# One of seven weight blocks of each unit resident in SBUF instead of two, six streamed

## The chip, the cores and the metric

The kernel runs on one core of one Trainium2 chip. The metric is device time in microseconds (us) of one execution, the median of several runs. Lower is better.

## What is computed

A gated feed-forward layer with a conditional norm, on 64 batches of 128 tokens (T = 128, D = 512, FF = 2048, all float32):

```
scale = cond @ norm_w.T + 1.0
ms = jnp.mean(x * x, axis=-1, keepdims=True)
h = x * (scale[:, None, :] * jax.lax.rsqrt(ms + EPS))
u = h @ up_w.T
val, gate = jnp.split(u, 2, axis=-1)
h = val * jax.nn.gelu(gate, approximate=False)
hq = act_quant(h)        # rounded to 8 bits, one scale per token
wq = weight_quant(down_w)  # rounded to -1, 0, 1
y = hq @ wq.T
return y + x
```

## The kernel before

**Tiling.** The 64 batches are worked in G = 16 groups of 4 batches (512 tokens each). The 2048 features are worked in NU = 8 units of 256 value and 256 gate features. So there are 128 unit passes, numbered n = 8g + u. After the units of group g come the down projection of group g - 1 (64 matmuls of 512 columns, with two sets of four small transposes between them), then the units of group g + 1.

**A unit.** The up projection of a unit is a 2x2 block product done by Strassen's scheme in seven products. Each product takes one weight block (V1, V2, T2, T3, T1, T4, G2) and one operand of the activations (A11, A12, S2, S3, S1, A22, S4). Both are split into a high and a low float16 part, so each product is 12 matmuls of 256 columns (`product`, line 1252). In a steady unit the order on TensorE (PE) is V1, V2, T2, T3, T1, T4, G2. The first product writes the unit's bank of PSUM and is signalled by `p1_ready`, the last one by `p3_ready`.

**Where the weight blocks lie.** A block is 1024 float16 values per partition, which is 2 KB on each of the 128 partitions and 256 KB in all. `RESIDENT` of the seven blocks of each of the 8 units stay in SBUF for the whole run, in `wres`. The other `STREAM = 7 - RESIDENT` lie in `wwin`, a window of two slots, one for even units and one for odd ones. Blocks with an index below `RESIDENT` are resident: with `RESIDENT = 2` these are V1 and V2.

**Preparing.** During group 0 the blocks are made on the chip: PE transposes them, ScalarE (ACT) writes the high half (`weight_high`, line 628), VectorE (DVE) the low half (`weight_low`, line 894). For each unit, `store_weights` (line 364) then writes its window slot to `ws_scratch` in DRAM. From the third unit on, `weight_high` for a block in the window waits until the store of two units earlier has landed (`ws_stored`).

**Streaming.** From group 1 on, each unit's blocks in the window are read back with one DMA, issued from SyncE's queue (SP) by `load_weights` (line 357). Its only wait is `p3_ready`: the load for unit n + 1 goes into the slot of unit n - 1, so it is issued when unit n - 1 is done, which is when unit n begins. PE waits for it with `ws_loaded`, before the first product that reads the window. Before the change this is the third product, T2.

**What else stands in SP's queue.** SP issues in program order, and a wait at its head holds all that is behind it. In each group from 2 to 14, after the load that is issued in unit 4 (the one for unit 5), SP issues `turn_sums` (line 348). This is a DMA transpose of operand sums for the next group. It waits for GpSimd's (POOL's) last subtraction of that tile (line 533, `lo_ready`), which follows ACT's and DVE's work in unit 4. Behind it stand `load_x` (four DMAs, `xin` at line 320 and `sc` at line 326), and only then the load for unit 6. At the end of a group stand further transposes, `load_x`, the eight stores of the output (line 371) and then the load for unit 1 of the next group. Group 1 has the same order with some more DMAs for `down_w`; group 15 prepares nothing and has no `turn_sums`.

Of the kernel before, what the change touches and what calls it, by code (L numbers as in the profile page):

```python
# [34 lines left out]
V1, V2, T2, T3, T1, T4, G2 = range(7)  # L35

W_ORDER = (V1, V2, T3, T1, T2, T4, G2)
RESIDENT = 2


def bass_bitlinear_glu_kernel(
# [18 lines left out]
    HT = T // 2  # L60
    STREAM = 7 - RESIDENT
    BLK = 1024
# [9 lines left out]
    with ExitStack() as ctx:  # L72
        def sb(name, shape, dt):
            return ctx.enter_context(nc.sbuf_tensor(name, shape, dt))

        def sem(name):
            return ctx.enter_context(nc.semaphore(name))

        wres = sb("wres", [P, NU * RESIDENT * BLK], F16)
        wwin = sb("wwin", [P, 2 * STREAM * BLK], F16)  # L80
# [86 lines left out]
        ws_loaded = [sem("ws_loaded0"), sem("ws_loaded1")]  # L167
# [85 lines left out]
        def wblock(u, b):  # L253
            if b < RESIDENT:
                return wres[:, (u * RESIDENT + b) * BLK:(u * RESIDENT + b + 1) * BLK]
            at = (u % 2) * STREAM + b - RESIDENT
            return wwin[:, at * BLK:(at + 1) * BLK]
# [4 lines left out]
        def wtile(u, b, part, jj, c):  # L262
            at = part * 512 + (jj * 2 + c) * P
            return wblock(u, b)[:, at:at + P]
# [311 lines left out]
        def _(act):  # L576
# [45 lines left out]
            def weight_high(c, i):  # L622
                act.wait_ge(wT_ready, 7 * c + i + 1)
                b = W_ORDER[i]
                if b >= RESIDENT and c >= 2:
                    act.wait_ge(p3_ready, c - 1)
# [597 lines left out]
        def _(pe):  # L1224
# [3 lines left out]
            def turn_weights(c, i):  # L1228
                b = W_ORDER[i]
                if i < 2:  # L1230
                    pe.wait_ge(wval_scaled, c + 1)
                elif b == G2:
                    pe.wait_ge(wgate_scaled, c + 1)
                else:
                    pe.wait_ge(t_made, 4 * c + i - 1)
                s = 7 * c + i
                if s > 3:
                    pe.wait_ge(wlo_ready, s - 3)
                src = wsource(c, b)
                for jj in range(2):  # L1240
                    for k in range(2):
                        at = (jj * 2 + k) * P
                        last = turn(wt_ps[s % 4][:, at:at + P], src[:, jj, k * P:(k + 1) * P], ident[:, :])
                last.then_inc(wT_ready, 1)

            def product(ps, u, w, a, par, fresh):

                for jj in range(2):
                    for k in range(2):
                        for w_part, a_part in ((0, 0), (0, 1), (1, 0)):  # L1250
                            first = jj == 0 and k == 0 and w_part == 0 and a_part == 0
                            last = pe.matmul(ps[:, jj * TH:(jj + 1) * TH], wtile(u, w, w_part, jj, k),  # L1252
                                             hT[:, par, a, a_part, k, :], start=fresh and first,
                                             stop=jj == 1 and k == 1 and w_part == 1, skip_group_check=True)
                return last

            def ready_operand(g, a):

                if g == 0 and a < S3:
                    pe.wait_ge(lo0_ready, a + 1)  # L1260
                elif g == 0 and a in (S3, S2):
                    pe.wait_ge(los0_ready, (S3, S2).index(a) + 1)
                elif g == 0:
                    pe.wait_ge(losp0_ready, (S1, S4).index(a) + 1)
                elif a < S3:
                    pe.wait_ge(a_turned, 32 * g)
                else:
                    pe.wait_ge(s_turned, 32 * g)

            def ready_block(c, b):  # L1270
                pe.wait_ge(wlo_ready, 7 * c + W_ORDER.index(b) + 1)

            def turns(u, k):

                if u == 0:
                    return (((0, 4),), ((0, 5),), ((0, 6),), ((1, 0),), ((1, 1),), ((1, 2),), ((1, 3), (1, 4)))[k]
                if u == 1:
                    return (((1, 5),), ((1, 6),), ((2, 0),), ((2, 1),), ((2, 2),), ((2, 3),),
                            ((2, 4), (2, 5), (2, 6)))[k]
                return ((u + 1, k),) if u + 1 < NU else ()  # L1280

            def unit(g, u, par, preparing=False, special=False):
                n = g * NU + u
                ps = f_ps[u % 2]

                def turn_behind(k):
                    if preparing:
                        for c, i in turns(u, k):
                            turn_weights(c, i)

                if n > 1:
                    pe.wait_ge(gelu1_ready, n - 1)
                if u == 0:
                    ready_operand(g, A11)
                if preparing:
                    ready_block(u, V1)
                product(ps, u, V1, A11, par, True).then_inc(p1_ready, 1)
                turn_behind(0)

                if n > 0:  # L1300
                    pe.wait_ge(val1_ready, n)
                if u == 0:
                    ready_operand(g, A12)
                if preparing:
                    ready_block(u, V2)
                product(v_ps, u, V2, A12, par, True).then_inc(p2_ready, 1)
                turn_behind(1)

                def sixth():
                    if u == 0:  # L1310
                        ready_operand(g, S2)
                    if preparing:
                        ready_block(u, T2)
                    else:
                        pe.wait_ge(ws_loaded[u % 2], 16 * (4 * g - 4 + u // 2 + 1))
                    pe.wait_ge(p1_copied, n + 1)
                    product(ps, u, T2, S2, par, False).then_inc(p6_ready, 1)

                def seventh():
                    if n > 0:  # L1320
                        pe.wait_ge(val2_ready, n)
                    if u == 0:
                        ready_operand(g, S3)
                    if preparing:
                        ready_block(u, T3)
                    product(g_ps, u, T3, S3, par, True).then_inc(p7_ready, 1)

                if n == 0:
                    seventh()
                    turn_behind(2)  # L1330
                    sixth()
                    turn_behind(3)
                else:
                    sixth()
                    if special and u == 0:
                        turn_max(0)
                    turn_behind(2)
                    seventh()
                    if special and u == 0:
                        pe.wait_ge(asum1_ready, 1)  # L1340
                        pe.matmul(down_ps[0][:, 0:1], ones[:, :], asum1[:, :], start=True,
                                  stop=True).then_inc(wsum_ready, 1)
                    turn_behind(3)

                if u == 0:
                    ready_operand(g, S1)
                if preparing:
                    ready_block(u, T1)
                pe.wait_ge(u2_copied, n + 1)
                product(ps, u, T1, S1, par, False).then_inc(p5_ready, 1)  # L1350
                if special and u == 0:
                    spread_scales(0)
                turn_behind(4)

                if u == 0:
                    ready_operand(g, A22)
                if preparing:
                    ready_block(u, T4)
                pe.wait_ge(p7_copied, n + 1)
                product(g_ps, u, T4, A22, par, False).then_inc(p4_ready, 1)  # L1360
                turn_behind(5)

                if u == 0:
                    ready_operand(g, S4)
                if preparing:
                    ready_block(u, G2)
                pe.wait_ge(gate2_ready, n + 1)
                product(ps, u, G2, S4, par, False).then_inc(p3_ready, 1)
                turn_behind(6)

            def turn_max(g):
                pe.wait_ge(max_ready, g + 1)
                for i in range(TG):
                    last = turn(stat_ps[:, i * P:(i + 1) * P], runmax2[:, i // 2, 0, (i % 2) * P:(i % 2 + 1) * P],
                                ident[:, :])
                last.then_inc(maxT_ready, 1)
# [54 lines left out]
            for u in range(NU):  # L1431
                unit(0, u, 0, preparing=True)
# [66 lines left out]
```

## Time and profile before

| | |
|---|---|
| median of 3 runs | 1510.76 us (1506.55 to 1515.14) |
| the profiled execution, device time | 1509.19 us |
| its span, first to last instruction | 1507.1 us |
| TensorE busy | 97% of the span |
| VectorE / ScalarE / GpSimd busy | 66% / 47% / 22% |
| DMA engines, mean busy share by queue q1 | 59.6% |
| mean granted TensorE clock | 0.991 |

The profile is of one execution. The 2.1 us between its device time and its span lie before the first and after the last instruction. PE stands for the matmuls, PEld for the loading of stationary operands, which overlaps them. SPq is SyncE's queue, where DMAs are issued. The granted clock is told as a share of 2.4 GHz: 1.00 is the upper of its two levels, 0.50 the lower one (1.2 GHz).

### The profile page before, as it was taken

Reading aid. Unit: us, or ns where it says so; the run is one execution under the profiler, and the core shown is the slowest. Engines: PE = TensorE matmul, PEld = TensorE weight load, DVE = VectorE, ACT = ScalarE, POOL = GpSimd, SP = SyncE. Lnnn points to the kernel's source line nnn. Section 1 sums busy time; section 2 is a strip of 40 time slices with the busy share of each in tenths; the row PEclk is TensorE's granted clock in tenths of the full one; section 3 lists DMA queues with packets and bytes.
Section 4 is the critical chain, followed back from the end, with each engine's and each line's share of the span. In section 5 each row is a group of like instructions: output and inputs, shape, how many; then the busy total and the mean of one; then the engine's idle time right before and its main releaser. Section 6 shows DMA issues by size and latency. Waiting matters only on the chain.

```text
span 1507.1 us, 30633 instructions
## 1 busy us (share of the span) xinstructions
PE 1457.1 (97%) x12164; PEld 1199.5 (80%) x12164; DVE 1000.4 (66%) x1349; ACT 707.5 (47%) x1158; POOL 328.2 (22%) x388
## 2 busy tenths in 40 slices
PE   6887899999999999999999999999999999999997
PEld 4776787878878787887878788787878878787883
DVE  6775675766766676665666667576766757676566
ACT  6776563434535343453535445353544535354342
POOL 4674012121211222121222211122221112222000
PEclk9998999999999999999999999999999999999999
DMA  5575696656565655656556565755556676555623
GB/s 156 188 259 164 221 219 185 175 166 208 165 196 186 177 169 173 200 176 201 185 148 186 161 213 181 205 186 144 184 164 213 184 198 194 144 182 166 192 106 84
DMA packets 175540, 271.42 MB, mean 180 GB/s; under 512 B 125248, under 2 KB 125824, under 8 KB 158400
## 3 DMA queue, kind: packets, MB, share of 16 engines
q1 hardware_dynamic: 175424, 269.69, 59.6%
q8 instruction: 96, 1.57, 0.4%
q14 instruction: 20, 0.16, 0.0%
HBM read 212.63 MB, written 27.39 MB: 159 GB/s over the span
## 4 chain that ended last, share of the span: by engine, by line
PE 45%; issue 41%; POOL 11%; DVE 1%; DMA 1%; SPq 0%; ACT 0%; POOLq 0%; DVEq 0%; ACTq 0%
PE banks L1252 36%; PE banks L1393 7%; POOL xs L533 2%; POOL ssum L525 1%; POOL stage L491 1%; POOL ssum L527 1%; PE banks L1226 1%; POOL ssum L517 1%; POOL rstd L484 1%; POOL xs L523 1%; POOL tmpw L498 1%; POOL tmpw L508 1%; POOL stage L502 1%; DMA wwin<-ws_scratch 1%; POOL tmpw L505 1%
## 5 line engine op out<-in xcount | busy, mean ns | idle before, releaser
L1252 PE MATMUL banks<-hT,wwin 128*128 128x256 f16 x7680 | 868.8, 273 | 27.2 <-ACT ta L634 11.3
L1252 PEld LDWEIGHTS banks<-hT,wwin 128*128 128x128 f16 x7680 | 750.8, 98 | 121.6 <-DVE wwin L894 12.0
L1252 PE MATMUL banks<-hT,wres 128*128 128x256 f16 x3072 | 358.7, 273 | 0.1
L1252 PEld LDWEIGHTS banks<-hT,wres 128*128 128x128 f16 x3072 | 301.0, 98 | 38.7 <-issue 0.5
L915 DVE TENSOR_TENSOR tcd<-banks,tcd 128x512 f32<-128x512 f32 x128 | 88.5, 691 | 217.9 <-PE banks L1252 217.9
L1393 PE MATMUL banks<-tern,q 128*128 128x512 bf16 x960 | 214.5, 379 | 0.0
L945 DVE TENSOR_TENSOR runmax<-tcd,runmax 128x1024 f32<-128x1024 f32 x112 | 140.2, 1252 | 99.7 <-ACT tcd L660 99.7
L634 ACT COPY ta<-banks 128x512 f32<-128x512 f32 x128 | 74.9, 586 | 217.8 <-PE banks L1252 217.8
L1393 PEld LDWEIGHTS banks<-tern,q 128*128 128x128 bf16 x960 | 93.9, 98 | 103.3
L669 ACT ACTIVATE tcd<-tcd,unscale 128x512 f32<-128x512 f32 x128 | 92.5, 722 | 134.5 <-DVE tcd L915 132.9
L954 DVE TENSOR_TENSOR h<-h,banks 128x1024 f32<-128x1024 f32 x128 | 154.8, 1211 | 0.0
L677 ACT ACTIVATE tcd<-banks,unscale 128x512 f32<-128x512 f32 x128 | 88.0, 688 | 139.0 <-PE banks L1252 138.4
L660 ACT ACTIVATE tcd<-h 128x1024 f32<-128x1024 f32 x112 | 118.6, 1059 | 28.2 <-DVE h L935 28.2
L640 ACT COPY tb<-banks 128x512 f32<-128x512 f32 x128 | 74.5, 582 | 105.4 <-PE banks L1252 105.3
L665 ACT COPY tcd<-banks 128x512 f32<-128x512 f32 x128 | 74.9, 585 | 98.9 <-PE banks L1252 89.9
L478 POOL TENSOR_TENSOR msq<-ssq,rms_consts 128x2 f32<-128x2 f32 x32 | 6.2, 195 | 504.2 <-ACT ssum L582 504.2
L929 DVE SCALAR_TENSOR_TENSOR h<-tb,unscale,tcd 128x512 f32<-128x512 f32 x128 | 103.6, 810 | 17.2 <-DVE tb L920 1.0
L935 DVE SCALAR_TENSOR_TENSOR h<-ta,unscale,tcd 128x512 f32<-128x512 f32 x128 | 104.4, 815 | 4.7 <-ACT tcd L677 0.9
L533 POOL TENSOR_TENSOR xs<-ssum,xs 128x512 f16<-128x512 f32 x60 | 70.6, 1196 | 157.9 <-ACT xs L603 157.9
L910 DVE TENSOR_TENSOR ta<-banks,ta 128x512 f32<-128x512 f32 x128 | 87.7, 685 | 24.9 <-ACT runmax L657 13.5
L987 DVE SCALAR_TENSOR_TENSOR xres<-banks,ctok,xres 128x512 f32<-128x512 f32 x64 | 47.7, 749 | 78.8 <-PE banks L1393 74.9
L920 DVE TENSOR_TENSOR tb<-banks,tb 128x512 f32<-128x512 f32 x128 | 87.7, 685 | 10.8 <-PE banks L1252 10.8
(120 smaller groups left out, 853.6 us busy)
## 6 DMA issues: line engine op xcount, KB each, us to landing
wwin<-ws_scratch SPq DMA_DIRECT2D x120, 1280.0 KB, 5.7
xres<-in_x_dram SPq DMA_DIRECT2D x68, 256.0 KB, 7.1
out_dram<-xres SPq DMA_DIRECT2D x128, 128.0 KB, 2.4
xin<-in_x_dram SPq DMA_DIRECT2D x60, 256.0 KB, 4.1
ws_scratch<-wwin SPq DMA_DIRECT2D x8, 1280.0 KB, 5.4
stage<-in_L_cond_up_w_dram SPq DMA_DIRECT2D x16, 512.0 KB, 4.6
sc<-scale_scratch SPq DMA_DIRECT2D x60, 128.0 KB, 3.8
q<-in_L_cond_down_w_dram SPq DMA_DIRECT2D x2, 1024.0 KB, 7.6
```

The costliest lines, as they stand in the source:

```text
L533: pool.tensor_tensor(xs[:, 2 * i:2 * i + 2, 1, :], ssum[:, 2 * i:2 * i + 2, :], xs[:, 2 * i:2 * i + 2, 0, :], ALU.subtract).then_inc(lo_re ...
L660: act.activation(dst, src, ACT.Abs).then_inc(abs_ready, 1)
L669: act.activation(tc, tc, ACT.Gelu, scale=unscale[:, u, 1:2]).then_inc(gelu2_ready, 1)
L677: act.activation(td, f_ps[u % 2], ACT.Gelu, scale=unscale[:, u, 1:2]).then_inc(gelu1_ready, 1)
L910: dve.tensor_tensor(t, v_ps, t, ALU.add).then_inc(val1_ready, 1)
L915: dve.tensor_tensor(tc, f_ps[u % 2], tc, ALU.add).then_inc(gate2_ready, 1)
L929: dve.scalar_tensor_tensor(out=h_half(u, 1), in0=two(tb[:, :]), scalar=unscale[:, u, 0:1], in1=two(tc), op0=ALU.mult, op1=ALU.mult).then_i ...
L935: dve.scalar_tensor_tensor(out=h_half(u, 0), in0=two(ta[:, u % 2, :]), scalar=unscale[:, u, 0:1], in1=two(td), op0=ALU.mult, op1=ALU.mult) ...
L945: dve.tensor_tensor(rm, tcd[:, :, :], rm, ALU.max).then_inc(maxstep, 1)
L954: dve.tensor_tensor(two(h_pair(u)), two(h_pair(u)), stat_ps.unsqueeze(1).to_broadcast([P, 2, NT]), ALU.mult).then_inc(hscaled, 1)
L1252: last = pe.matmul(ps[:, jj * TH:(jj + 1) * TH], wtile(u, w, w_part, jj, k), hT[:, par, a, a_part, k, :], start=fresh and first, stop=jj = ...
L1393: last = pe.matmul(down_ps[i % 2], q[:, k * NT + i * P:k * NT + (i + 1) * P], tern[:, k * D:(k + 1) * D], start=k == 0, stop=k == NF - 1)
```

## The change

`RESIDENT` goes from 2 to 1. Only V1 stays in `wres`; V2 moves to the window. This follows from it:

- `wres` shrinks from 32 KB to 16 KB per partition, `wwin` grows from 20 KB to 24 KB.
- Each load of line 357 and each store of line 364 moves 128 rows of 12 KB instead of 10 KB: 1536 KB instead of 1280 KB.
- PE's wait for `ws_loaded` moves from the third product (T2) to the second (V2).
- In group 0, `weight_high` of V2 gets the waits of a window block (`p3_ready`, `ws_stored`).

```diff
-RESIDENT = 2
+RESIDENT = 1
...
                 if preparing:
                     ready_block(u, V2)
+                else:
+                    pe.wait_ge(ws_loaded[u % 2], 16 * (4 * g - 4 + u // 2 + 1))
                 product(v_ps, u, V2, A12, par, True).then_inc(p2_ready, 1)
...
                     if preparing:
                         ready_block(u, T2)
-                    else:
-                        pe.wait_ge(ws_loaded[u % 2], 16 * (4 * g - 4 + u // 2 + 1))
                     pe.wait_ge(p1_copied, n + 1)
```

PE's order in a steady unit before, with the first matmul of each product and what it waits for. The two rows of `wres` are V1 and V2, the row after them is T2:

```order
L1252 MATMUL banks<-hT,wres 128x256 [waits gelu1_ready]
L1252 MATMUL banks<-hT,wres 128x256 x11
L1252 MATMUL banks<-hT,wres 128x256 [waits val1_ready]
L1252 MATMUL banks<-hT,wres 128x256 x11
L1252 MATMUL banks<-hT,wwin 128x256 [waits p1_copied,ws_loaded0]
L1252 MATMUL banks<-hT,wwin 128x256 x11
```

The same six rows of the changed kernel:

```order
L1252 MATMUL banks<-hT,wres 128x256 [waits gelu1_ready]
L1252 MATMUL banks<-hT,wres 128x256 x11
L1252 MATMUL banks<-hT,wwin 128x256 [waits ws_loaded0,val1_ready]
L1252 MATMUL banks<-hT,wwin 128x256 x11
L1252 MATMUL banks<-hT,wwin 128x256 [waits p1_copied]
L1252 MATMUL banks<-hT,wwin 128x256 x11
```

The wait for the streamed weights now stands one product earlier. The order of the products and their number are as they were.

SP's queue in a steady group before, from the loads issued in units 2 and 3 to the one that stands behind `load_x`:

```order
L357 DMA wwin<-ws_scratch 128x5120 [waits p3_ready] x2
L342 DMA_TRANSPOSE hT<-xs 128x12x128 [waits lo_ready,p3_ready]
L357 DMA wwin<-ws_scratch 128x5120 [waits p3_ready]
L348 DMA_TRANSPOSE hT<-xs 128x16x128 [waits lo_ready]
L320 DMA xin<-in_x_dram 64x2x512 [waits lo_ready]
L320 DMA xin<-in_x_dram 64x2x512
L326 DMA sc<-scale_scratch 64x512 x2
L357 DMA wwin<-ws_scratch 128x5120 [waits p3_ready] x3
```

The same stretch of the changed kernel:

```order
L357 DMA wwin<-ws_scratch 128x6144 [waits p3_ready] x2
L342 DMA_TRANSPOSE hT<-xs 128x12x128 [waits lo_ready,p3_ready]
L357 DMA wwin<-ws_scratch 128x6144 [waits p3_ready]
L348 DMA_TRANSPOSE hT<-xs 128x16x128 [waits lo_ready]
L320 DMA xin<-in_x_dram 64x2x512 [waits lo_ready]
L320 DMA xin<-in_x_dram 64x2x512
L326 DMA sc<-scale_scratch 64x512 x2
L357 DMA wwin<-ws_scratch 128x6144 [waits p3_ready] x3
```

Nothing moved in this queue. Each load has 6144 values per partition instead of 5120.

## Rows read from the trace of the kernel before

**Rows 1.** The page, busy time, share of the span and instructions of each engine.
```profile
PE 1457.1 (97%) x12164; PEld 1199.5 (80%) x12164; DVE 1000.4 (66%) x1349; ACT 707.5 (47%) x1158; POOL 328.2 (22%) x388
```

**Rows 2.** The waits, whole span: engine, line, releaser; us in total, times, longest.
```profile
PE banks L1252 <- DMA wwin<-ws_scratch: 8.0, 5, 5.4
PEld banks L1252 <- DMA wwin<-ws_scratch: 5.1, 9, 1.7
```

**Rows 3.** The chain that ended last, in order of time: start us, us, what.
```profile
824.32 1.16 POOL xs L533
...
838.13 15.89 PE banks L1252 x144
...
868.71 73.36 PE banks L1252 x672
```

**Rows 4.** The page, DMA issues: KB each, median us from issue to landing.
```profile
wwin<-ws_scratch SPq DMA_DIRECT2D x120, 1280.0 KB, 5.7
```

**Rows 5.** Timeline of SP, group 8: start us, us, engine, line, operation.
```profile
816.69 0.33 SPq L357 DMA_DIRECT2D wwin<-ws_scratch  x1
825.50 1.32 SPq L348 DMA_TRANSPOSE hT<-xs  x1
826.86 1.98 SPq L320 DMA_DIRECT2D xin<-in_x_dram  x2
828.88 1.24 SPq L326 DMA_DIRECT2D sc<-scale_scratch  x2
830.17 15.03 SPq L357 DMA_DIRECT2D wwin<-ws_scratch  x3
```

**Rows 6.** Timeline of PE, group 8, units 5 and 6: V1 and V2.
```profile
825.66 2.78 PE L1252 MATMUL banks<-hT,wres 128*128 128x256 f16 x24
834.83 2.78 PE L1252 MATMUL banks<-hT,wres 128*128 128x256 f16 x24
```

**Rows 7.** DMA issues, unit 6's load alone, groups 2, 7 and 8.
```profile
wwin<-ws_scratch SPq DMA_DIRECT2D x1, 1280.0 KB, 6.1
...
wwin<-ws_scratch SPq DMA_DIRECT2D x1, 1280.0 KB, 8.5
...
wwin<-ws_scratch SPq DMA_DIRECT2D x1, 1280.0 KB, 7.9
```

**Rows 8.** Timeline, unit 6 of group 2 (SP, PE) and of group 7 (PE).
```profile
298.72 5.18 SPq L357 DMA_DIRECT2D wwin<-ws_scratch  x2
...
306.00 6.71 PE L1252 MATMUL banks<-hT,wwin 128*128 128x256 f16 x60
...
745.23 2.78 PE L1252 MATMUL banks<-hT,wres 128*128 128x256 f16 x24
749.40 6.72 PE L1252 MATMUL banks<-hT,wwin 128*128 128x256 f16 x60 [1.39 <-DMA wwin<-ws_scratch]
```

**Rows 9.** DMA view of the stretch 799.40 to 802.60, inside one undisturbed load.
```profile
DMA packets 113, 1.16 MB, mean 362 GB/s; under 512 B 0, under 2 KB 0, under 8 KB 0
```

**Rows 10.** Timeline, group 9: SP's loads for units 1 and 2, and PE's unit 1.
```profile
872.34 5.88 SPq L357 DMA_DIRECT2D wwin<-ws_scratch  x2
...
877.71 2.78 PE L1252 MATMUL banks<-hT,wres 128*128 128x256 f16 x24
```

**Rows 11.** Timeline of PE, group 1, unit 0.
```profile
147.95 2.78 PE L1252 MATMUL banks<-hT,wres 128*128 128x256 f16 x24
156.10 2.72 PE L1252 MATMUL banks<-hT,wwin 128*128 128x256 f16 x12 [5.36 <-DMA wwin<-ws_scratch]
```

**Rows 12.** Stretches: us, busy (count) of PE, PEld, DVE, ACT, POOL; PEclk, DMA share, GB/s.
```profile
153.00:160.00 7.00, 3.90 (x19) 3.08 (x20) 2.88 (x5) 1.30 (x3) 0.00 (x0) 0.51 0.98 412
...
747.00:750.00 3.00, 1.61 (x16) 1.21 (x14) 2.10 (x3) 2.61 (x6) 0.20 (x2) 1.00 0.97 375
```

**Rows 13.** Group 0, unit 1's store: timeline of SP and ACT, DMA issue.
```profile
47.79 0.34 SPq L364 DMA_DIRECT2D ws_scratch<-wwin  x1
...
ws_scratch<-wwin SPq DMA_DIRECT2D x1, 1280.0 KB, 8.5
...
61.56 1.05 ACT L628 CAST wres<-banks 128x512 f16<-128x512 f32 x2
```

## Prediction

> **What bounds the kernel now.** I read the shares first: PE is busy 97% of the span, the next engine 66% [rows 1]. Then the chain that ended last: from 838 us on it is PE alone, with 672 matmuls of a group's units in 73.36 us and nothing between them [rows 3]. That gives 73.36 / 672 = 0.109 us per matmul, 1.31 us for a product of 12, and 9.17 us for a unit of seven products. The reader should see that PE has no spare time in a steady group. A wait that PE gets is added to the time in full, and no later gap takes it back. Then the waits. PE and PEld already wait for streamed weights: 9 waits of PEld, 5.1 us in all, and 5 of PE, 8.0 us in all, of which one is 5.4 us [rows 2]. So the stream is nearly hidden, not quite.
>
> Where those waits lie is told by SP's queue. In group 8 the load for unit 5 is issued at 816.69. The next one, for unit 6, could be issued when unit 4 ends, which is when unit 5 begins, 825.66 [rows 5, 6]. But `turn_sums` stands ahead of it and is held until POOL's line 533 ends at 825.48 [rows 3]. Its transpose and the four DMAs of `load_x` then take SP from 825.50 to 830.12, and the load goes out at 830.17 [rows 5], 4.5 us late. It also shares the DMA engines with what was issued just ahead of it and takes 7.9 us instead of the median of 5.7 [rows 4, 7]. It lands at 838.1. Unit 6 starts at 834.83 [rows 6], so V2 starts at 836.14 and T2 could start at 837.45. It starts at 838.13 [rows 3].
>
> **The change part by part.**
>
> *PE's wait moves one product forward, in unit 6.* This happens in groups 1 to 14, 14 times. Where T2 now waits for the landing, V2 will wait for it instead, and V2 itself is no longer done while PE waits. That costs one product, 1.31 us, each time, plus whatever the landing moves back. In nine groups (3 to 8, 10, 11 and 14) T2 waits now: these are the nine waits of PEld, the longest in group 7, where V1 begins at 745.23 and T2 at 749.40 [rows 2, 8]. In the other five the load lands ahead of T2 by a margin. The widest is group 2's: issued at 298.72, landed 6.1 us later at 304.8, T2 at 306.00, a margin of 1.2 us [rows 7, 8]. Read in the same way, groups 1, 9, 12 and 13 have 0.05, 0.72, 0.58 and 0.33 us. The five margins add to 2.9 us, of which 0.05 us each is the time from landing to PE's start in any case, so 2.65 us come off.
>
> *The load is 256 KB larger.* The trace has no load of this size. Inside an undisturbed load the engines move 362 GB/s [rows 9], so 262,144 bytes take 0.7 us. The floor is the 412 GB/s of a stretch with several transfers in flight [rows 12], 0.6 us. The ceiling is all of the 5.7 us growing by a fifth, 1.1 us, which would be so if the fixed part grew too. I take 0.7, as the first row is of the same transfer. A gain is excluded, since the issue stays where it is and there are more bytes.
>
> The sum for unit 6: 14 x (1.31 + 0.7) - 2.65 = 25.5 us.
>
> *The first load, group 1 unit 0.* Here there is no earlier unit to hide the load. PE starts unit 0 at 147.95 and T2 at 156.10, after waiting 5.36 us [rows 11]. It costs the same 1.31 + 0.7 = 2.0 us. PE's clock falls to the lower level in this wait: it is 0.51 over the stretch from 153 to 160 [rows 12], so the first product after it takes 2.72 us. That is paid already; a longer wait may shift it by a microsecond either way.
>
> *All other loads.* They are issued as a unit begins and must be there one unit and one product later, 10.5 us, instead of 11.8. At 5.7 + 0.7 us they are covered by some 4 us. The tight ones are those for unit 1, held behind the output stores at the start of a group. Group 9's is the latest: issued at 872.34, landing about 5.7 us later at 878.0, while V2 of unit 1 will be wanted at 877.71 + 1.31 = 879.0 [rows 4, 10]. That leaves 1.0 us, and 0.3 us after the change. The other groups have 1.2 to 2.7 us. Cost nothing; what hides it is unit 0. If it were late by 0.5 us in 13 groups it would be 6.5 us.
>
> *Group 0.* The stores grow by the same 0.7 us, and ACT's copy of V2 now needs the store of two units before to have landed. The nearest case is unit 3: unit 1's store goes out at 47.79, lands 8.5 us later at 56.3, and ACT's two copies for unit 3 begin at 61.56 [rows 13]. There are 5 us left, or 4.5 after the change. Cost nothing. The waits for `p3_ready` are past by then: ACT has already copied the first product of the next unit.
>
> *Instructions.* PE has the same matmuls, and V2 carries two waits where T2 did. SBUF is freed, but nothing is put in its place. Zero.
>
> In all 25.5 + 2.0 = 27.5 us. Against the profiled execution's own time this is 1509.2 + 27.5 = 1536.7 us. The median of the runs is 1.6 us above that execution, so 1538 us is the forecast for the median, 1.8% slower.
>
> **The rivals.**
>
> *A, as above:* the late load decides, 1538 us. With 0.6 us for the extra bytes it is 1536.5, with 1.1 us 1544.
>
> *B, the clock falls in the new waits.* The waits in unit 6 grow from at most 1.55 us (749.40 - 745.23 - 2.62, group 7) to that plus 2.0, so 3.6 us there and 2.0 to 2.7 us in the eight others that wait now. At a wait of 1.55 us the clock was held, 1.00 from 747 to 750; at 5.4 us it fell [rows 11, 12]. The lengths to come lie between these. One fall costs what the stretch from 153 to 160 shows: 3.9 us of busy PE at the lower level, about half of it lost, 1.9 us, up to 3.5 us if PE is busy for all 7 us. Group 7 alone gives 1540 to 1542, all nine 1555 to 1570. Against it: most are nearer to 1.55 than to 5.4.
>
> *C, hidden, not slower: about 1511 us.* The place is again unit 6. From the issue at 830.17 to V2 at 836.14 there are 6.0 us. The undisturbed load takes 5.7 us, and a load that landed within 6.0 would leave no wait; the point from which it decides is this 6.0. By the same rows of before, the 14 loads concerned take from 6.1 us (group 2) to 8.5 us (group 7) [rows 7] with a fifth fewer bytes, and even an undisturbed one would need 6.4. For it speaks only that a load is issued a whole unit ahead everywhere else. The Trainium skill (DMA: Bandwidth & Descriptors, Anatomy of one DMA) has a transfer at about 2.0 us plus its bytes over 436 GB/s. By that the larger load would take 5.6 us and be hidden. The trace disagrees: the smaller one takes 7.9 us in this place, as transposes and row loads are still in the engines.
>
> *D, the loads for unit 1 become late too.* It decides from 1.0 us of growth on. At the 1.1 us bound one or two groups touch it; with contention on top, 13 groups at 0.5 us give 6.5 us and with A's upper case 1551.
>
> *E, the change doesn't do what it says.* The order of instructions shows it done: 6144 values per load, and V2 reads `wwin`. No chance.
>
> **How the numbers follow.** A 0.80, B 0.12, D 0.04, C 0.04. The range starts from A's low case, 1536.5, less what the median of other runs may be off (before, they spread 4.4 us either way) and less the 2 us of the first load and some 2 us of group 1, whose units have waits of their own that could take it in: 1527. It ends where A's high case with D, or the falls of clock in up to half of the nine groups, come out: 1554. Outside it are C and the rest of B, under 0.2. A measurement of this kernel can tell about 0.5% (7.5 us) from no change. Slower by more than that: A, B, D and nothing of C, 0.95. Within it: most of C, 0.04. Faster by more than 0.5%: 0.01, since even the whole of the present waits in unit 6 going away gives some 5 us.
>
> **What would show it.** In the profile of after, PE's waits for `wwin<-ws_scratch` should number about 15 and add up to 35 us or so: 14 of 0.7 to 3.6 us, in unit 6, before V2 (a row of 12 `wres` matmuls, then the wait), and one of about 7 us at 149 us. The load's landing should read 6.4 us in the median and 6.8 to 9.2 for unit 6. The groups' units should take about 75.4 us instead of 73.4. The granted clock should stay at 1.00 in the steady groups; if it doesn't, B. I am wrong if unit 6's waits are absent (C), if the median landing is 6.8 us or more (the size term), or if waits stand in unit 1 (D).

## The result and the profile after

| | before | changed |
|---|---|---|
| median | 1509.38 us (4 runs, 1506.55 to 1515.14) | 1549.32 us (4 runs, 1540.89 to 1557.13) |
| ratio | 1 | 1.0263 (95% interval 1.0205 to 1.0321) |
| profiled execution, span | 1507.1 us | 1553.8 us |
| mean granted clock in it | 0.991 | 0.981 |

The change makes the kernel 2.6% slower, 40 us. The forecast was 1538 us with a range of 1527 to 1554, so 27.5 us were forecast and 40 came. The four runs lie in two pairs, 1541 to 1543 and 1556 to 1557 us; the median stands between them, and the profiled execution is of the upper pair.

The page of the changed kernel: PE's share has fallen although its busy time rose by 14.3 us with the same 12164 matmuls (before: [rows 1]). The same work took longer. The matmuls of line 1252 that read the window now have 58.2 us of idle time ahead of them, 40.7 us of it released by the streamed load. The load of 1536 KB lands after 6.9 us in the median (before: 5.7, [rows 4]).

```profile
PE 1471.4 (95%) x12164; PEld 1205.7 (78%) x12164; DVE 1001.5 (64%) x1349; ACT 708.8 (46%) x1158; POOL 328.2 (21%) x388
...
L1252 PE MATMUL banks<-hT,wwin 128*128 128x256 f16 x9216 | 1050.6, 275 | 58.2 <-DMA wwin<-ws_scratch 40.7
...
wwin<-ws_scratch SPq DMA_DIRECT2D x120, 1536.0 KB, 6.9
```

The waits of the changed kernel (engine, line, releaser; us in total, times, longest), against [rows 2]:

```profile
PE banks L1252 <- DMA wwin<-ws_scratch: 40.7, 16, 7.8
```

Sixteen waits: 14 in unit 6, one at the first load and one in unit 1 of group 12. Before, PE had 5 and PEld 9 such waits, all but one short (one wait of the kernel can stand in both lists).

Group 8 again, the timeline of SP and then of PE in the changed kernel (start us, us, engine, line, operation). It answers to [rows 5] and [rows 6]:

```profile
844.26 0.33 SPq L357 DMA_DIRECT2D wwin<-ws_scratch  x1
853.07 1.32 SPq L348 DMA_TRANSPOSE hT<-xs  x1
854.43 1.97 SPq L320 DMA_DIRECT2D xin<-in_x_dram  x2
856.45 1.24 SPq L326 DMA_DIRECT2D sc<-scale_scratch  x2
857.74 5.19 SPq L357 DMA_DIRECT2D wwin<-ws_scratch  x2
```

```profile
853.24 1.47 PE L1252 MATMUL banks<-hT,wres 128*128 128x256 f16 x12
854.55 8.02 PE L1252 MATMUL banks<-hT,wwin 128*128 128x256 f16 x72
862.41 1.47 PE L1252 MATMUL banks<-hT,wres 128*128 128x256 f16 x12
866.20 9.69 PE L1252 MATMUL banks<-hT,wwin 128*128 128x256 f16 x72 [2.31 <-DMA wwin<-ws_scratch]
```

SP's queue is as late as it was: the transpose goes out when POOL is done, the four row loads follow, and unit 6's load is issued 4.5 us after unit 5 began (857.74 against 853.24). It took 8.3 us. V1 of unit 6 starts at 862.41, V2 could start at 863.72 and starts at 866.20, a wait of 2.48 us. In unit 5 the 72 matmuls behind V1 take 8.02 us. In unit 6 they take 9.69 us, 1.67 us more. The stretches of the changed kernel tell why (us; busy and count of PE, PEld, DVE, ACT, POOL; PEclk, DMA share, GB/s). The first five are unit 6 of group 8 (some of them overlap), the last two that of group 11, which waits 3.34 us and keeps its clock:

```profile
864.00:866.00 2.00, 0.00 (x0) 0.00 (x0) 1.10 (x3) 2.00 (x4) 0.00 (x0) 1.00 0.70 264
866.20:866.70 0.50, 0.50 (x5) 0.45 (x6) 0.50 (x1) 0.50 (x2) 0.00 (x0) 1.00 1.13 442
866.80:870.10 3.30, 3.30 (x17) 2.26 (x16) 0.70 (x2) 0.03 (x1) 1.09 (x3) 0.50 0.48 194
866.00:870.00 4.00, 3.80 (x21) 2.78 (x22) 1.50 (x2) 0.80 (x3) 1.09 (x3) 0.59 0.60 240
870.00:876.00 6.00, 6.00 (x56) 5.33 (x55) 2.56 (x4) 1.97 (x4) 0.00 (x0) 0.99 0.01 4
...
1138.00:1141.00 3.00, 0.22 (x3) 0.00 (x0) 2.11 (x3) 2.71 (x6) 0.00 (x0) 1.00 0.86 303
1141.00:1145.00 4.00, 3.60 (x34) 3.26 (x34) 0.83 (x2) 0.75 (x3) 1.09 (x3) 1.00 0.58 231
```

PE stood still until 866.20. When it went on, its granted clock was still at the upper level, and half a us later it was at the lower one: 0.50 over 866.8 to 870.1. From 866 to 870 PE got through 21 matmuls; group 11 got through 34 in a stretch of the same length. This happened in 7 of the 14 units (groups 1, 2 and 5 to 9). In the six from group 2 on it cost 1.66 or 1.67 us each, in group 1 1.2 us beyond what that unit lost before.

The first load, from PE's timeline, against [rows 11]. V1 starts at 148.74, and V2 starts after a wait of 7.76 us. V2 and T2 together take 5.28 us at the lower clock, where two products take 2.6 us otherwise:

```profile
148.74 1.47 PE L1252 MATMUL banks<-hT,wres 128*128 128x256 f16 x12
157.97 5.28 PE L1252 MATMUL banks<-hT,wwin 128*128 128x256 f16 x24 [7.76 <-DMA wwin<-ws_scratch]
```

The 46.7 us by which the span grew, each read from the starts of PE's products in the two traces:

| where | us |
|---|---|
| waits in unit 6 of groups 1 to 14: 34.8 ahead of V2, where 4.0 stood ahead of T2 | +30.7 |
| lower clock behind those waits (the rest of unit 6's growth) | +11.1 |
| group 1 unit 0, from V1 to the next unit: 20.84 against 17.61 | +3.2 |
| unit 1 of groups 3 and 12, new waits of 0.25 and 0.56 | +0.8 |
| start of group 1, 148.74 against 147.95 | +0.8 |

### The profile page after: what moved, and what is told of

Same layout as the page of the kernel before. It is cut to its first block, busy times and chain, and to the rows that moved or that the text cites. A ratio compares the mean times of both kernels' runs of the same rounds, so it can differ in the third digit from the quotient of the medians.

```text
span 1553.8 us, 30639 instructions
## 1 busy us (share of the span) xinstructions
PE 1471.4 (95%) x12164; PEld 1205.7 (78%) x12164; DVE 1001.5 (64%) x1349; ACT 708.8 (46%) x1158; POOL 328.2 (21%) x388
## 4 chain that ended last, share of the span: by engine, by line
issue 71%; POOL 15%; PE 10%; DVE 1%; DMA 1%; SPq 0%; POOLq 0%; ACT 0%; DVEq 0%; ACTq 0%
PE banks L1252 6%; POOL xs L533 3%; PE banks L1393 2%; POOL ssum L525 2%; POOL ssum L527 2%; POOL ssum L517 1%; POOL rstd L484 1%; POOL xs L523 1%; POOL stage L491 1%; POOL ssum L518 1%; POOL tmpw L498 1%; POOL tmpw L508 1%; POOL stage L502 1%; PE banks L1226 1%; POOL tmpw L505 0%
## 5 line engine op out<-in xcount | busy, mean ns | idle before, releaser
L1252 PE MATMUL banks<-hT,wwin 128*128 128x256 f16 x9216 | 1050.6, 275 | 58.2 <-DMA wwin<-ws_scratch 40.7
L1252 PEld LDWEIGHTS banks<-hT,wwin 128*128 128x128 f16 x9216 | 907.1, 99 | 178.2 <-issue 48.0
L945 DVE TENSOR_TENSOR runmax<-tcd,runmax 128x1024 f32<-128x1024 f32 x112 | 140.2, 1252 | 99.7 <-ACT tcd L660 99.7
L1252 PE MATMUL banks<-hT,wres 128*128 128x256 f16 x1536 | 189.8, 274 | 0.1
L1252 PEld LDWEIGHTS banks<-hT,wres 128*128 128x128 f16 x1536 | 150.7, 98 | 21.3 <-issue 0.5
```

The lines of the kernel that those rows point to most:

```text
L945: dve.tensor_tensor(rm, tcd[:, :, :], rm, ALU.max).then_inc(maxstep, 1)
```

## The experiments

The names: theory L is the prediction's (unit 6's late load sets the time), K its rival B (the clock falls in the new waits), S a rival formed after the result: the added traffic costs as such, wherever the wait stands. In the edits, `...` stands for lines left out. The medians stand beside that of the kernel before on the same chip.

### The wait alone

```diff
 RESIDENT = 2
                 if preparing:
                     ready_block(u, V2)
+                else:
+                    pe.wait_ge(ws_loaded[u % 2], 16 * (4 * g - 4 + u // 2 + 1))
                 product(v_ps, u, V2, A12, par, True).then_inc(p2_ready, 1)
...
-                    else:
-                        pe.wait_ge(ws_loaded[u % 2], 16 * (4 * g - 4 + u // 2 + 1))
```

> The kernel before, with one edit: PE's wait for the streamed weights stands ahead of V2 although V2 is resident, as in the changed kernel; the loads keep their 1280 KB. Theory L (the late load of unit 6 sets the time, and every product that PE can no longer do ahead of its landing is lost): 14 waits in unit 6, each one product (1.31 us) longer than before less the margins of five groups, so 15.7 us, and 1.3 us at the first load: 17 us slower, about 1526 us, with the loads landing after 5.7 us as before. Rival S (the added bytes do the harm): no change, 1509 us. Rival K (the clock): it falls only where a wait grows long enough; the waits here are 0.1 to 2.9 us, so at most one or two falls, 2 us each.

Measured: 1530.65 us against 1510.55, ratio 1.0132 (1.0107 to 1.0158). Half of the whole loss is there with not a byte more. PE's timeline in unit 6 of groups 8 and 12 shows V2, which reads resident weights, standing behind the load's landing:

```profile
844.78 1.47 PE L1252 MATMUL banks<-hT,wres 128*128 128x256 f16 x12
848.14 1.47 PE L1252 MATMUL banks<-hT,wres 128*128 128x256 f16 x12 [1.89 <-DMA wwin<-ws_scratch]
...
1201.65 1.47 PE L1252 MATMUL banks<-hT,wres 128*128 128x256 f16 x12
1205.07 2.07 PE L1252 MATMUL banks<-hT,wres 128*128 128x256 f16 x12 [1.95 <-DMA wwin<-ws_scratch]
```

The 14 waits add up to 20.5 us, 16.4 more than before, where 15.7 were expected. In group 12 the 12 matmuls take 2.07 us instead of 1.47: there the clock fell, as in group 5. S, which expected nothing here, is refuted as the whole cause. The 20 us are 3 more than L gave. In the profile the two falls cost 1.66 us each, and the first load's unit grew by 2.8 us where L had 1.3; against that, group 1's unit 6 took 1.1 us of its wait into waits that it had anyway, and group 1 began 1.0 us earlier.

### The size alone

```diff
+    SLOT = STREAM * 1024 + 512
...
-        ws_dram = nc.dram_tensor("ws_scratch", [NU, P, STREAM * BLK], F16).ap()
+        ws_dram = nc.dram_tensor("ws_scratch", [NU, P, SLOT], F16).ap()
-        wwin = sb("wwin", [P, 2 * STREAM * BLK], F16)
+        wwin = sb("wwin", [P, 2 * SLOT], F16)
...
```

The lines left out place the blocks in the longer slots and have POOL write zeros into the added parts at the start.

> The kernel before, with V1 and V2 resident and the wait ahead of T2, but each window slot, load and store made half a block longer (1408 KB instead of 1280 KB; the added part holds zeros that nothing reads, since a whole block doesn't fit beside two resident ones). Theory L: the load lands some 0.45 us later (half of the 0.9 to 1.0 us that the undisturbed loads grew by in the changed kernel), of which unit 6 of ten groups feels the whole and four a part or nothing: 5 to 6 us slower, about 1515 us. Rival S (the added traffic as such slows PE, wherever the wait stands): half of the 40 us of the whole change, 1529 us.

Measured: 1515.78 us against 1510.55, ratio 1.0037 (1.0022 to 1.0053). That is 5.2 us, within what L has; S wanted 19. The loads land after 6.4 us in the median. The agreement in size is partly luck: in the profiled execution (1518.58 us, above the median) unit 6's loads land 0.8 us later than in the kernel before and not 0.45, and T2's waits there add up to 13.1 us where 4.0 stood.

### The load first

```diff
-                        if u == 4:
+                        if u == 5:
                             turn_sums(g + 1, 0, par)
                             load_x(g + 1, 1)
```

The same is done in group 1. As each unit's load is issued at the head of the loop, this puts unit 6's load ahead of both.

> The changed kernel (1536 KB, wait ahead of V2), with one edit: in groups 1 to 14 SP issues unit 6's load ahead of the transpose of line 348 and the four row loads, not behind them. Theory L: unit 6's load goes out 0.3 us after unit 5 begins like all others and lands some 6.5 us later, 4 us ahead of V2, so all 14 waits vanish and with them the falls of the clock. What is left over the kernel before is the first load (2 to 5 us), less the 4 us that unit 6 waits in the kernel before: 1507 to 1512 us. Rival S: the bytes are the same, so it stays at 1540 or more. If the transpose and the row loads become late instead, the next group's operands are late, and ACT and POOL wait, from 1515 us on.

Measured: 1514.30 us against 1510.55, ratio 1.0020 (1.0008 to 1.0032). With the loads as large as ever and the wait still ahead of V2, 3.8 us are left of the 40. S falls for good. Two waits for weights are left in the trace, the first load's and one in unit 1. The time is 2 us over the upper end of what L gave. The waits say why: `tb` is ACT's copy of the unit's PSUM bank, for which PE's T1 waits, and the row of ACT's line 582 is the first work on the new `xin` (rows of PE's and ACT's waits, then SP's timeline in group 6):

```profile
PE banks L1252 <- ACT tb L640: 10.2, 10, 1.7
...
ACT ssum L582 <- DMA xin<-in_x_dram: 8.8, 8, 2.1
PE banks L1252 <- DMA wwin<-ws_scratch: 8.4, 2, 8.1
```

```profile
652.28 0.32 SPq L357 DMA_DIRECT2D wwin<-ws_scratch  x1
652.65 8.68 SPq L348 DMA_TRANSPOSE hT<-xs  x1
661.37 1.28 SPq L320 DMA_DIRECT2D xin<-in_x_dram  x2
```

Right behind a load, the transpose holds SP for 8.68 us instead of 1.3. `xin` goes out 7 us later than it did relative to unit 5, ACT waits for it in unit 6 ahead of `tb`, and PE's T1 waits for `tb`, 1.7 us in this group. One wait was replaced with a smaller one.

### PE kept busy in the wait

```diff
+                if u == 6 and not preparing:
+                    ...
+                    for i in range(12):
+                        pe.matmul(down_ps[0][:, 0:TH], wtile(u, V1, 0, 0, 0), hT[:, par, A11, 0, 0, :],
+                                  start=True, stop=True, skip_group_check=True)
                 if u == 0:
                     ready_operand(g, A12)
```

> The changed kernel, with 12 more matmuls of 256 columns ahead of V2 in unit 6 of groups 1 to 15, into a PSUM bank that is free then; nothing reads them. They take 1.3 us at the upper clock and lie in the wait of 1.4 to 3.9 us that is there anyway (group 15 has none, so it pays 1.3 us). Theory K (the falls of the granted clock in seven of the 14 waits cost what goes beyond the waits themselves, about 1.7 us each in the profile of after): the idle stretch becomes at most 2.6 us, the clock stays at 1.00 in groups 2 to 14, and the time is 1540 to 1543 us, with less spread between runs. Rival (the waits alone set the time, the clock does not matter): 1549 us or 1.3 us more.

Measured: 1537.41 us against 1510.55, ratio 1.0184 (1.0155 to 1.0214). The clock did not fall in any unit 6. But the time is 3 us below the lowest that K gave, and in its profile unit 6's loads also landed earlier than in that of the changed kernel. So the two were run side by side.

> The changed kernel as it is, to have it on the same chip as the run with the added matmuls and to see how its time goes with its clock. Theory L with K (late load, plus falls of the clock in some of the waits): 1541 to 1557 us, and the runs with the lower granted clock (0.981 against 0.989) are the longer ones. If the clock has nothing to do with it, time and clock are unrelated.

> The kernel of the earlier run again (12 matmuls more ahead of V2 in unit 6), beside the changed kernel on one chip, since the loads of unit 6 landed 0.5 us earlier in its profile than in that of the changed kernel, which may be the chip or the run. Theory K: on the same chip it is 6 to 12 us faster than the changed kernel, with no fall of the clock in groups 2 to 14. If the earlier landings alone made the difference, the two are within 2 us here.

Measured on that chip: the changed kernel 1552.99 us, ratio 1.0276 (1.0253 to 1.0299); with 12 matmuls more in each of 15 units 1536.24 us, ratio 1.0172 (1.0148 to 1.0197). More work, 16.8 us less time. The two intervals of the ratio don't overlap. One of its units, group 9's unit 6: V1, the added matmuls (line 1305), then V2 after a short wait, and 8.03 us for the 72 matmuls that took 9.69 in the changed kernel's group 8:

```profile
940.37 1.47 PE L1252 MATMUL banks<-hT,wres 128*128 128x256 f16 x12
941.68 1.47 PE L1305 MATMUL banks<-hT,wres 128*128 128x256 f16 x12
944.24 8.03 PE L1252 MATMUL banks<-hT,wwin 128*128 128x256 f16 x72 [1.09 <-DMA wwin<-ws_scratch]
```

The two profiles had 8 falls and 1 fall in unit 6. Added up, what the units took from V2's start on is 12 us less with the added matmuls, and that is the clock's part. The 14 loads also landed earlier here, 45.4 us after the starts of their units in sum, against 52.2; that is up to 6.8 us more, less what the added matmuls cost where there was no wait to hide them. So K holds for the larger part, and the expectation that no clock would fall in groups 2 to 14 missed by one. Why the loads land earlier with the added matmuls is not known. Nor do time and clock go together closely: of the nine runs of the changed kernel the four with a clock of 0.981 took 1555.98 to 1557.13 us, those with 0.983 to 0.989 took 1540.89 to 1552.99, so the direction is as K has it and the amounts vary. Four of the nine runs lie above the end of the forecast's range, 1554.

### Both places in SP's order mended

```diff
+                if c == NU - 1:
+                    sp.wait_ge(ws_stored[0], 8 * NU)
+                    load_weights(NU - 1, NU - 1)
                 if c in (4, 7):
                     turn_sums(1, c // 6, 1)
...
-            sp.wait_ge(ws_stored[0], 8 * NU)
             sp.wait_ge(ws_stored[1], 8 * NU)
-            load_weights(NU - 1, NU - 1)
...
-                        if u == 4:
-                            turn_sums(g + 1, 0, par)
+                        if u == 5:
                             load_x(g + 1, 1)
+                            turn_sums(g + 1, 0, par)
```

> The changed kernel with two edits in SP's order. In groups 1 to 14 unit 6's load goes first, then the four row loads, then the transpose of line 348 (in the earlier run with the load first, xin landed late and ACT held PE's T1 in unit 6 of some groups, up to 1.9 us). And the very first load, for group 1 unit 0, is issued right behind the last store, ahead of the transpose and the row loads of that place. Theory L: all 14 waits are gone, the new ones on ACT too (8 us in the earlier profile), and the first wait of 7.8 us shrinks to 0 to 3 us, its fall of the clock with it: 1500 to 1506 us, faster than the kernel before. If the store of 1536 KB ahead of it holds the first load back, its wait stays and the time is 1507 us or more.

> The kernel before (two blocks resident, 1280 KB, wait ahead of T2) with the same two edits in SP's order. Theory L: its 4 us of waits in unit 6 go and the first wait of 5.4 us with its fall of the clock (2 us) too: 1498 to 1502 us. The difference to the changed kernel with the same order is what the larger load costs once nothing is late: 0 to 4 us. Rival S (the bytes cost as such): 10 us or more between the two.

Measured: the changed kernel in this order 1503.01 us, ratio 0.9944 (0.9925 to 0.9963) to the kernel before; the kernel before in this order 1500.72 us, ratio 0.9931 (0.9913 to 0.9950). Both are faster than either kernel of the study. The difference between them is 2.3 us, and the two intervals overlap. So with nothing late the sixth streamed block costs almost nothing. In the two profiles the difference is 2.1 us, and it lies in group 1: in its start and in its units 1 and 4, all other units take the same time. PE's timeline of the first unit of group 1 in the changed kernel so ordered: where 7.76 us were waited, 1.49 are left, and the clock holds.

```profile
147.94 1.47 PE L1253 MATMUL banks<-hT,wres 128*128 128x256 f16 x12
150.90 1.47 PE L1253 MATMUL banks<-hT,wwin 128*128 128x256 f16 x12 [1.49 <-DMA wwin<-ws_scratch]
```

Then each edit by itself:

> The changed kernel with the first of the two edits alone: in groups 1 to 14 unit 6's load first, then the four row loads, then the transpose. The first load stays where it was. Theory L: the 14 waits for weights are gone, and as xin now goes ahead of the transpose, ACT is in time too and the 8 us of the version with the transpose ahead of xin don't appear. What stays over the version with both edits (1503 us) is the first wait, whose unit took 19.5 to 20.8 us instead of 13.6: 1509 to 1511 us. If ACT's wait for xin was not what held PE's T1 there, it stays near 1514 us.

> The kernel before with the second edit alone: the load for group 1 unit 0 is issued right behind the last store, ahead of the transpose and the row loads. Theory L: the wait of 5.4 us before T2 of that unit and the fall of the clock in it go (its unit took 17.6 us, and 13.6 us in the version with both edits), while the 4 us of waits in unit 6 stay: 1505 to 1507 us.

Measured: 1509.69 us (ratio 0.9992, 0.9977 to 1.0006) for the changed kernel with the order in unit 5 alone, as expected; 1507.49 us (0.9974, 0.9961 to 0.9987) for the kernel before with the first load alone, half a us above what L gave. In that one's profile the first unit took 14.98 us and not 13.6, and the waits in unit 6, which were to stay at 4 us, were 7.1. With that one place in SP's order mended the changed kernel is level with the kernel before. With `xin` ahead of the transpose PE's waits for `tb` fall from 10.2 to 5.0 us (4.6 in the kernel before). SP's timeline of group 8 has the transpose holding SP until 836.04, with nothing behind it but unit 7's load, which goes out half a us late:

```profile
826.43 0.32 SPq L357 DMA_DIRECT2D wwin<-ws_scratch  x1
826.79 1.72 SPq L320 DMA_DIRECT2D xin<-in_x_dram  x2
828.56 1.24 SPq L326 DMA_DIRECT2D sc<-scale_scratch  x2
829.85 6.19 SPq L348 DMA_TRANSPOSE hT<-xs  x1
836.08 9.02 SPq L357 DMA_DIRECT2D wwin<-ws_scratch  x2
```

## Why the prediction was right, and where it was not

**The bound and the place: right.** PE had no spare time, and the loss fell in unit 6 of groups 1 to 14 and at the first load, behind the same two DMAs and four row loads of SP's queue. The order experiments show it as the cause: with the load moved ahead, at its full size and with the wait still ahead of V2, the loss is gone. But the 1538 us with bounds of 1536.5 and 1544 that went with this mechanism were too low. What was measured lies in the part of the range that was there for falls of the clock and for late loads of unit 1.

**One product more in each wait: right.** 15.7 us were counted and 16.4 measured with the wait alone.

**The larger load: under-sized in unit 6.** The term was 0.7 us, with 1.1 as its ceiling. Unit 6's landings came 0.99 us later on average relative to their units (51.2 us in sum against 37.4 for 14 units), and PE started 0.14 us after a landing, where it had been 0.05. That makes the waits 30.7 us longer instead of 25.5. It is not one execution's scatter: in this order of the queue the three profiles with 1280 KB have landings that add up to 37.4, 36.9 and 39.4 us, the two with 1536 KB 51.2 and 52.2. The text named a median landing of 6.8 us or more as the sign that this term is wrong; it was 6.9. Part of that median is loads that run beside the one before. For a load with nothing beside it, group 9's for unit 1, the two profiles have 5.7 and 6.4 us, the 0.7 that was taken. Why it is more in unit 6 is open: with half the added bytes unit 6's loads landed 0.8 us later on average, and with all of them and the added matmuls in PE's order 0.2 and 0.6 us later.

**The clock: counted at zero in the forecast, and that was the step that failed.** Rival B had the mechanism, the place and the price (1.9 to 3.5 us a fall; measured 1.66 in a steady unit of this profile, a little less), but only a chance of 0.12, on the ground that most waits would be nearer to the length at which the clock had held than to the one at which it had fallen. It fell in 7 of 14, for 11.1 us. All waits of up to 1.9 us in the profile of after kept the clock; of the nine longer ones, 2.2 to 3.9 us, seven lost it. Two rows, one with a wait of 1.55 us and one of 5.4, say nothing on what is between them. Falls in up to half of the nine units set the upper end of the range, but the forecast itself had none.

**The sum with what it lacked.** The forecast for the profiled execution was 1536.7 us, and it took 1555.98. The terms that were missing are 5.2 us (longer waits in unit 6), 11.1 (the clock behind them), 1.2 (the first load), 0.8 (unit 1) and 0.8 (the start of group 1), and with them it is 1555.8. The forecast of 1538 and seven falls at 1.66 us give 1550, close to the median of 1549.32, but that is luck: it leaves out the longer waits, and no profile shows how many falls the two shorter runs had; their mean clock, 0.985 and 0.989 against 0.981, says that they had fewer.

**The first load: 2.0 us counted, 3.2 measured** in its unit. The wait grew by 2.4 us (7.76 against 5.36), the rest is the lower clock, at which V2 now ran as well as T2. The text had allowed a microsecond either way. In the second profile of the changed kernel this unit took 19.48 us, 1.9 more than before, so the place scatters by more than a microsecond.

**Rival C (hidden): out.** All 14 loads came after V2 could have started, by 1.3 us and more. The Trainium skill (DMA: Bandwidth & Descriptors, Anatomy of one DMA) has about 2.0 us and the bytes over 436 GB/s as a fit for DMAs issued from GpSimd; these loads are issued from SP. Worked out from it, 5.6 us is an estimate for this load. The trace has 6.4 us for the undisturbed one and 8.3 in unit 6 of group 8, and the measurement decides.

**Rival D (unit 1): a little.** Two groups, 0.8 us together. It was not group 9, for which the sum left 0.3 us of cover and which kept it, but groups 3 and 12, whose loads took 7.8 and 8.1 us from issue to landing, where those of the other groups from 2 on took 6.3 to 6.7.

**Group 0 and the other loads: right.** No store held ACT's copies up. All that is left there is 0.8 us at the start of group 1, and that start lies anywhere from 147.71 to 148.74 in the profiles that share the changed kernel's group 0.

## What to carry to other kernels

Before asking how much longer a transfer becomes, look up when it is issued: a load with a whole unit of 9.2 us ahead of it had lost half of that to what stood in front of it in an in-order queue, and only there did its size and its deadline matter. Putting the load with the nearest deadline first, and the DMA that holds the queue longest last, made the kernel before 10 us faster and the changed one 50 us, and left 2.3 us between them. Where a wait grows on an engine whose clock depends on its activity, price the falls as part of the forecast as soon as the waits pass the longest one that is known to have been harmless.

## What the runs showed of the hardware

- PE's clock fell to the lower level in unit 6 after some waits of 2.1 to 4.1 us and not after others of up to 3.3 us, so the length of the wait alone does not tell them apart. A fall in a steady unit cost 1.66 us in the first profile of the changed kernel and 1.3 to 2.8 us in the second. Twelve matmuls that nothing needs, put into each wait, made the kernel 16.8 us faster on the same chip, about 12 us of it by the clock.
- The DMA transpose of line 348 held SP for 1.3 to 3.4 us in the place that it has in the two kernels, and for 6.5 to 8.8 us right behind a load of 1536 KB (8.68 us in group 6 of the version with the load first). All that stands behind it in the queue waits as long.
- The time from issue to landing of the same load in the same place ranges from 6.9 to 8.9 us over the groups of one execution. No run here explains that spread.
